# A gated attention and LoRA kernel on eight cores: another order of its first transfers and of all engines' programs

## The chip, the cores and the metric

The kernel runs as one program on the 8 cores of a Trainium2 chip. Each core has five engines with a program of their own: TensorE (PE: matmuls and transposes), VectorE (DVE), ScalarE (ACT), GpSimd (POOL) and SyncE (SP), which here issues all transfers. An engine works through its program strictly in order and waits where a semaphore has not reached its value; so an instruction that waits holds up everything behind it on its engine. The metric is the time on the device, in microseconds (us), of the slowest core.

## The reference

The input x has the form (2, 2048, 2048): two entries n, channels c and positions l. Cut to what is computed:

```python
xn  = layernorm(x, axis=-1)                      # over the 2048 positions of a row
q   = transpose(xn, (2, 0, 1))                   # per position: 2 entries of 2048 channels
prob = softmax(einsum('lnc,lmc->lnm', q, q) / c ** 0.5, axis=-1)
s   = xn + transpose(einsum('lnm,lmc->lnc', prob, q), (1, 2, 0))

base    = einsum('bsd,od->bso', xn, W_base) + b_base
weights = sparsemax(einsum('bsd,ed->bse', xn, W_router) + b_router)   # 8 experts
h       = einsum('bsd,edr->bser', xn, lora_A)                         # rank 16
g   = silu(base + einsum('bser,bse,ero->bso', h, weights, lora_B))
out = x + s * g
```

## The kernel before

**Split.** A core has one of four groups of channels and one of two halves of the positions. Its x comes as 32 tiles of 128 rows by 2048 positions, each in an "own" half (`xo`, the half whose output the core makes) and a "rest" half (`xr`). Tiles 0 to 7 are its own rows; of the other 24 only the row statistics and the dot products of the two entries are needed (pairs of tiles: `products`, `diff_squared`, `fold`, `reduce`).

**Tiles 0 to 7.** `stats(t, half)` on VectorE takes mean and variance (for some tiles ScalarE does it, `row_sums` and `row_squares`), `factors` on GpSimd makes the factor 1/sqrt, `normalise` (VectorE for tile 0, ScalarE for 1 to 7) applies it, `transposes(t, k)` on TensorE turns four blocks of 128 columns into one of three PSUM banks `tp`, `tile_hi` on ScalarE rounds them to f16 and `tile_lo` on VectorE writes the rounding error as a second f16. `tile_lo` also frees the bank: `transposes` number i waits for the `tile_lo` of number i - 3. `hidden(t)` multiplies a tile with A and the router, `hidden_out` copies that out, `mix` makes the weights of four tiles, and `mixed_transposes`, `mixed_hi`, `mixed_lo` are the same three steps for the mixed product.

**Weights.** W comes in eight blocks of 128 outputs. Their scale comes from a sum of squares (for blocks 0 and 1 a Gram matrix on TensorE, `gram`, its diagonal on VectorE, `gram_sum`, a sum on TensorE, `total`, and `block_scale` on VectorE; for later blocks `squares` on ScalarE). `weights_hi` and `weights_lo` make the two f16 parts, blocks 0 and 1 in four pieces, the others in two. A goes the same way: `gram_aug`, `gram_sum_aug`, `total_aug`, `scales(0, 2, ...)`, then `aug_hi` and `aug_lo`.

**Product.** `base(f)` makes 128 outputs for 512 rows, 16 steps of k with three matmuls each (high by high, low by high, high by low), in one of three banks `z`; `lora(f)` adds the experts' part; `gate(f)` on ScalarE is the silu. There are 16 such groups f; the first is taken tile by tile. Behind all row sums come `dots`, the softmax of two entries (`weights_of_entries`, `exponentials`), and per group `put_together`, `other_parts`, `half_s`, `times_gate`, `add_x` and `store`.

**Order.** Each engine's program is a list of such calls, written out by hand one below the other, in the functions of the engines. That list alone sets the order; the steps hold their own waits. `warm(n)` on TensorE is n matmuls of 128x256 into `z[0]` whose result nobody reads; with a semaphore it first waits for that. At the head SyncE issues a transfer of 128x8 values of x into `ex` (`touch_x`, line 349; nothing but a wait in `weights_of_entries` refers to it), A in two halves with the router, x 0 in four pieces of 256 KB (`load_first(h, part)`: h is own or rest; the first own piece raises `s_xo[0]`, the first rest piece `s_xr[0]`), then x 1, the first part of lora_B ("B", `load_b(0)`), and W 0.

Of the kernel before, what the change touches and what calls it, by code (L numbers as in the profile page):

```python
# [15 lines left out]
def build(nc, x_nat, w_t, a_t, r_t, lora_b, bias_t, b_router, x_t, out_t):  # L16
# [48 lines left out]
    with ExitStack() as ctx:  # L65
# [89 lines left out]
        s_touch = sem("s_touch")  # L155
# [154 lines left out]
        def _(sp):  # L310
# [36 lines left out]
            def touch_x():  # L347

                sp.dma_start(ex[:, 0:E], x_nat[0][:, 0:E]).then_inc(s_touch, 16)

# [41 lines left out]
            load_own(2)  # L392
            load_rest(2)
            load_w(1, 1)
            load_w(1, 0)
            load_vectors()
            load_own(3)
            load_rest(3)
            load_own(4)
            load_w(2, 0)  # L400
            load_w(2, 1)
            load_own(5)
            load_rest(5)
            load_rest(4)
            load_rest(6)
            load_b(1)
            load_own(7)
            load_own(6)
            load_own(8)
            load_w(3, 1)  # L410
            load_own(9)
            load_w(3, 0)
            load_rest(7)
            load_own(10)
            load_rest(9)
            load_own(12)
            load_w(4, 0)
            load_rest(8)
            load_own(13)
            load_own(11)  # L420
            load_rest(10)
            load_w(4, 1)
            load_rest(11)
            load_rest(12)
            load_own(15)
            load_rest(13)
            load_rest(14)
            load_own(14)
            load_own(17)
            load_own(16)  # L430
            load_rest(16)
            load_rest(15)
            load_rest(18)
            load_rest(19)
            load_rest(17)
            load_own(18)
            load_rest(21)
            load_own(19)
            load_own(21)
            load_own(20)  # L440
            load_rest(20)
            load_rest(23)
            load_rest(22)
            load_own(22)
            load_rest(26)
            load_own(23)
            load_w(5, 1)
            load_w(5, 0)
            load_rest(24)
            load_own(25)  # L450
            load_rest(25)
# [3 lines left out]
            load_rest(27)  # L455
            load_own(29)
            load_rest(28)
            load_own(30)
            load_own(28)
            load_own(31)  # L460
            load_w(6, 1)
            load_rest(29)
            load_rest(30)
            load_w(7, 1)
            load_rest(31)
            load_w(6, 0)
            load_xt(9)
            load_xt(5)
            load_xt(7)
            load_xt(8)  # L470
            load_w(7, 0)
            load_xt(6)
            load_xt(4)
            load_xt(1)
            load_xt(3)
            load_xt(2)
            load_xt(0)
            store(3)
            load_xt(11)
            load_xt(10)  # L480
            store(4)
            load_xt(14)
            load_xt(12)
            store(2)
            load_xt(13)
            store(6)
            store(7)
            store(5)
            store(1)
            store(9)  # L490
            store(0)
            load_xt(15)
            store(8)
            store(11)
            store(10)
            store(13)
            store(14)
            store(15, 0)
            store(12)
# [7 lines left out]
        def _(pool):  # L507
# [83 lines left out]
            factors(4, 1, True)  # L591
            factors(5, 1, True)
            fold(0, 1)
# [7 lines left out]
            pair_factors(7)  # L601
            pair_factors(8)
            fold(3, 1)
            pair_factors(9)
            pair_factors(10)
            fold(4, 1)
            pair_factors(11)
            fold(5, 1)
            pair_factors(12)
            pair_factors(13)  # L610
            fold(6, 1)
            pair_factors(14)
            pair_factors(15)
            put_together(0)
            fold(7, 1)
            put_together(1)
            put_together(2)
            add_x(0)
            put_together(3)
            put_together(4)  # L620
            put_together(5)
            put_together(6)
            put_together(7)
            put_together(8)
            add_x(1)
            add_x(2)
            add_x(3)
            add_x(4)
            add_x(5)
            add_x(6)  # L630
# [6 lines left out]
            put_together(15)  # L637
            add_x(9)
# [5 lines left out]
        def _(act):  # L644
# [131 lines left out]
            row_sums(1)  # L776
            lora_b_scale(0)
            tile_hi(0, 0)
            tile_hi(0, 1)
            row_squares(1)  # L780
            tile_hi(0, 2)
            tile_hi(0, 3)
            weights_hi(0, 0)
# [17 lines left out]
            hidden_out(1)  # L801
            squares(2, 1)
            tile_hi(2, 2)
            tile_hi(2, 3)
            normalise(3)
            tile_hi(3, 0)
            tile_hi(3, 1)
            weights_hi(2, 0)
            weights_hi(2, 1)
            tile_hi(3, 2)  # L810
            normalise(4)
            tile_hi(3, 3)
            hidden_out(2)
            tile_hi(4, 0)
            diff_squared(0)
            normalise(5)
            diff_squared(1)
            tile_hi(4, 1)
            tile_hi(4, 2)
            tile_hi(4, 3)  # L820
            hidden_out(3)
            tile_hi(5, 0)
            tile_hi(5, 1)
            squares(3, 0)
            normalise(6)
            lora_b_scale(1)
            squares(3, 1)
            hidden_out(4)
# [3 lines left out]
            tile_hi(6, 0)  # L832
            tile_hi(6, 1)
            tile_hi(6, 2)
            normalise(7)
            hidden_out(5)
            tile_hi(6, 3)
            tile_hi(7, 0)
# [848 lines left out]
```

## Time and profile before

| | us |
|---|---|
| median of 3 runs (lowest to highest) | 256.51 (256.38 to 256.77) |
| the profiled execution | 256.27 |
| its span, core 6 (252.1 on core 0 to 254.5) | 254.5 |
| TensorE busy | 244.8 (96%), 1702 matmuls |
| VectorE busy | 197.3 (78%) |
| ScalarE busy | 177.6 (70%) |
| GpSimd busy | 131.4 (52%) |
| moved by DMA | 52.30 MB, 206 GB/s |

The span runs from the first to the last instruction of the slowest core; the execution's own time is 1.8 longer than it. All rows below are of core 6. In the timeline, neighbours of one line are merged (x52), an engine's idle time stands in brackets with what ended it, and a matmul's duration is modelled: what counts is where the next one starts. Line numbers are those of the kernel before; names like `tp` or `xo` are tiles, `xo<-x_nat` a transfer from the input.

### The profile page before, as it was taken

The page shows a single profiled execution, that of the slowest core. Times are in us where ns is not written, and L with a number is a line of the kernel's source. Part 1 is how long each engine was busy: PE and PEld are TensorE (multiplying, and loading weights), DVE is VectorE, ACT ScalarE, POOL GpSimd, SP SyncE. Part 2 cuts the span into 40 slices and gives each one's busy share as a digit, 9 for nine tenths or more (in the row PEclk, how much of TensorE's full clock was granted, in tenths as well). Part 3 has the DMA queues.
Part 4 walks back from the last instruction along what each step waited for, and adds up shares of the span by engine and source line. Part 5 has one row for each costly group of instructions (what it writes and reads, how often), then busy time and mean ns, then how long its engine had stood idle before and what let it go on. Part 6 is the DMA issues. An engine that isn't in the chain of part 4 may idle for free.

```text
span 254.5 us, 4878 instructions; the slowest of 8 cores (252.1 to 254.5 us)
## 1 busy us (share of the span) xinstructions
PE 244.8 (96%) x1702; PEld 150.0 (59%) x1702; DVE 197.3 (78%) x373; ACT 177.6 (70%) x307; POOL 131.4 (52%) x225
## 2 busy tenths in 40 slices
PE   8389999999999999999999999999999999999994
PEld 5269999999789744444344343444344444444594
DVE  0167999999899889699897992979984377996571
ACT  2057979897777889966694799939937878235621
POOL 2020334067530513619797873574774906999900
PEclk9959999999999999999999999999999999999999
DMA  5999999994699463997869989689819600029644
GB/s 124 182 374 279 297 248 255 307 195 185 168 160 377 167 126 97 251 274 261 193 230 276 325 211 294 207 185 332 227 24 226 248 3 0 3 68 316 213 149 165
DMA packets 17880, 52.30 MB, mean 206 GB/s; under 512 B 2368, under 2 KB 3008, under 8 KB 17856
## 3 DMA queue, kind: packets, MB, share of 16 engines
q1 hardware_dynamic: 17856, 51.99, 71.9%
q8 instruction: 14, 0.23, 0.4%
q14 instruction: 10, 0.08, 0.1%
HBM read 47.79 MB, written 4.19 MB: 204 GB/s over the span
## 4 chain that ended last, share of the span: by engine, by line
PE 93%; DMA 4%; SPq 1%; DVE 0%; ACT 0%; issue 0%; DVEq 0%
PE z L1474 22%; PE z L1476 21%; PE z L1477 21%; PE hb L1359 6%; PE tp L1339 6%; PE z L1451 4%; DMA xo<-x_nat 4%; PE red L1431 3%; PE hb L1361 3%; PE z L1485 1%; PE z L1487 1%; PE z L1486 1%; PE z L1371 1%; PE tp L1477 0%; PE tp L1476 0%; PE tp L1474 0%
## 5 line engine op out<-in xcount | busy, mean ns | idle before, releaser
L1477 PE MATMUL z<-yt_hi,w_lo 128*128 128x512 f16 (+2 forms) x320 | 103.7, 334 | 0.0
L1476 PE MATMUL z<-yt_lo,w_hi 128*128 128x512 f16 (+2 forms) x320 | 103.7, 334 | 0.0
L1474 PE MATMUL z<-yt_hi,w_hi 128*128 128x512 f16 (+2 forms) x320 | 102.9, 334 | 0.0
L571 POOL TENSOR_TENSOR xo<-xo 128x1024 f32<-128x1024 f32 x16 | 37.5, 2360 | 31.3 <-DVE xo L1116 20.1
L1474 PEld LDWEIGHTS z<-yt_hi,w_hi 128*128 128x128 f16 x320 | 31.1, 99 | 28.3 <-issue 3.4
L1477 PEld LDWEIGHTS z<-yt_hi,w_lo 128*128 128x128 f16 x320 | 31.3, 98 | 25.3
L1476 PEld LDWEIGHTS z<-yt_lo,w_hi 128*128 128x128 f16 x320 | 31.3, 98 | 24.2
L535 POOL TENSOR_SCALAR ve<-mv 128x2 f32<-128x2 f32 (+1 forms) x20 | 7.2, 358 | 58.7 <-DVE mv L960 48.8
L957 DVE BATCH_NORM_STATS2 bn<-xo 128x6 f32<-128x512 f32 x48 | 30.1, 674 | 3.2 <-DMA xo<-x_nat 3.2
L957 DVE BATCH_NORM_STATS2 bn<-xr 128x6 f32<-128x512 f32 x48 | 30.3, 673 | 0.0
L1018 DVE SCALAR_TENSOR_TENSOR w_lo<-w_raw,scale,w_hi 128x1024 f16<-128x1024 f32 (+1 forms) x20 | 23.1, 1169 | 3.7 <-ACT w_hi L679 3.6
L1114 DVE SCALAR_TENSOR_TENSOR xo<-xo,rstd 128x1024 f32<-128x1024 f32 x12 | 18.8, 1571 | 8.9 <-ACT xo L733 8.9
L679 ACT ACTIVATE w_hi<-w_raw,scale 128x1024 f16<-128x1024 f32 (+1 forms) x20 | 19.0, 970 | 8.7 <-DVE scale L995 8.7
L1359 PE MATMUL hb<-a_hl,yt_hi 128*128 128x272 f16 x128 | 23.2, 279 | 0.0
L1361 PE MATMUL hb<-a_hl,yt_lo 128*128 128x136 f16 x128 | 22.8, 223 | 0.0
L733 ACT ACTIVATE xo<-xo,off,rstd 128x1024 f32<-128x1024 f32 x12 | 14.6, 1235 | 11.5 <-POOL off L557 11.5
L717 ACT ACTIVATE yt_hi<-tp 128x512 f16<-128x512 f32 x32 | 17.5, 594 | 6.4 <-PE tp L1339 6.4
L1028 DVE TENSOR_TENSOR yt_lo<-tp,yt_hi 128x512 f16<-128x512 f32 x32 | 20.4, 676 | 0.4 <-issue 0.2
L585 POOL TENSOR_TENSOR xo<-xo,xr 128x512 f32<-128x512 f32 x11 | 15.1, 1399 | 9.1 <-DVE xo L1132 9.1
L1451 PE MATMUL z<-ones 128*128 128x256 f16 x109 | 17.1, 325 | 2.5 <-DMA xo<-x_nat 1.3
L749 ACT ACTIVATE g<-z,bias,unscale 128x512 f32<-128x512 f32 (+2 forms) x17 | 12.2, 735 | 9.5 <-PE z L1487 9.5
L579 POOL TENSOR_TENSOR xo<-yt_hi,yt_lo 128x512 f32<-128x512 f16 x16 | 18.4, 1178 | 0.0
(145 smaller groups left out, 406.1 us busy)
## 6 DMA issues: line engine op xcount, KB each, us to landing
xo<-x_nat SPq DMA_DIRECT2D x31, 512.0 KB, 8.6
xr<-x_nat SPq DMA_DIRECT2D x31, 512.0 KB, 9.3
w_raw<-w_t SPq DMA_DIRECT2D x16, 512.0 KB, 9.4
xr<-x_t SPq DMA_DIRECT2D x16, 256.0 KB, 6.9
out_t<-xo SPq DMA_DIRECT2D x15, 256.0 KB, 4.1
g<-a_t SPq DMA_DIRECT2D x2, 512.0 KB, 6.5
xo<-x_nat SPq DMA_DIRECT2D x2, 256.0 KB, 11.0
xr<-x_nat SPq DMA_DIRECT2D x2, 256.0 KB, 10.8
```

Source lines behind the costliest of these rows:

```text
L571: q.tensor_tensor(second, second, first, ALU.add).then_inc(s_fold, 1)
L679: a(w_hi[:, b % WRING, part], w_raw[:, b % RAWRING, part], ACT.Copy, scale=scale[:, 2 + b:3 + b])\
L957: v.bn_stats(bn[:, slot, c, :], chunks(t, CH)[c])
L1018: v.scalar_tensor_tensor(out=w_lo[:, b % WRING, part], in0=w_raw[:, b % RAWRING, part], scalar=one, in1=w_hi[:, b % WRING, part], op0=ALU. ...
L1028: v.tensor_tensor(yt_lo[part], tp[i % TPBANKS][:, :].rearrange("p (k r) -> p k r", k=4), yt_hi[part], ALU.subtract).then_inc(s_lo, 1)
L1114: v.scalar_tensor_tensor(out=x1, in0=x1, scalar=rstd[:, one], in1=x0, op0=ALU.mult, op1=ALU.subtract)
L1359: mm(hb[:, 0:2 * AUG], yt_hi[:, k, t * P:(t + 1) * P], a_hl[:, k, :, :].rearrange("p h r -> p (h r)"), start=(k == 0), stop=False)
L1361: last = mm(hb[:, 0:AUG], yt_lo[:, k, t * P:(t + 1) * P], a_hl[:, k, 0, :], start=False, stop=(k == KB - 1))
L1451: mm(z[0][:, 0:2 * P], warm_f16[:, 0:P], warm_f16[:, :], start=True, stop=True)
L1474: mm(out, w_hi[:, w, ks], yt_hi[:, k, cols], start=(k == 0 and (start == 0 or f == GROUPS - 1)), stop=False)
L1476: mm(out, w_hi[:, w, ks], yt_lo[:, k, cols], start=False, stop=False)
L1477: mm(out, w_lo[:, w, ks], yt_hi[:, k, cols], start=False, stop=False)
```

## The change

It has three parts. The small transfer at the head is gone, with its semaphore and its wait. SyncE's first transfers now are A, the two own pieces of x 0, B, the two rest pieces, x 1 (rest first), W 0, then the own halves of tiles 2 and 4. And the lists of all five engines are in another order; what each step does is the same. On TensorE the number of warm-up matmuls goes from 109 to 103.

```diff
@@ SyncE
-            touch_x()
             load_a(1)
             load_a(0)
             load_first(0, 0)
+            load_first(0, 1)
+            load_b(0)
+            load_first(1, 0)
             load_first(1, 1)
-            load_first(0, 1)
-            load_first(1, 0)
+            load_rest(1)
             load_own(1)
-            load_rest(1)
-            load_b(0)
             load_w(0, 0)
             load_w(0, 1)
...
@@ GpSimd
             factors(4, 1, True)
+            fold(0, 1)
             factors(5, 1, True)
-            fold(0, 1)
             factors(6, 1, True)
...
@@ ScalarE
             weights_hi(0, 2)
+            hidden_out(0)
             weights_hi(0, 3)
             normalise(1)
-            hidden_out(0)
...
@@ VectorE, in weights_of_entries
                 dve.wait_ge(s_dots, 1)
-                dve.wait_ge(s_touch, 16)
@@ VectorE
             gram_sum_aug()
+            stats(0, 0)
             scales(0, 2, [64, 42])
-            stats(0, 0)
             stats(0, 1)
...
@@ TensorE
+            pe.wait_ge(s_ident, 1)
             gram_aug(0)
             gram_aug(1)
+            warm(10, s_xo[0], 16)
             total_aug()
-            warm(10, s_xo[0], 16)
-            pe.wait_ge(s_ident, 1)
             warm(12, s_xr[0], 16)
...
             lora(3)
+            total(4)
+            reduce(2)
             base(4, 6, 16)
```

VectorE's first instructions in the kernel before; `tot` to `scale` are the scales of A, `bn` and `mv` the statistics of tile 0:

```order
L964 SCALAR_TENSOR_TENSOR junk_g,ssq<-z,ident 128x128 x2
L984 TENSOR_SCALAR tot<-red 128x2
L990 TENSOR_SCALAR half_exp<-tot 128x2
L994 TENSOR_SCALAR unscale<-half_exp 128x1 x2
L995 TENSOR_SCALAR scale<-half_exp 128x2
L957 BN_STATS bn<-xo 128x6 x2
L957 BN_STATS bn<-xr 128x6 x2
L960 BN_AGGR mv<-bn 128x2
```

The same place in the changed kernel:

```order
L958 SCALAR_TENSOR_TENSOR junk_g,ssq<-z,ident 128x128 x2
L951 BN_STATS bn<-xo 128x6 x2
L978 TENSOR_SCALAR tot<-red 128x2
L984 TENSOR_SCALAR half_exp<-tot 128x2
L988 TENSOR_SCALAR unscale<-half_exp 128x1 x2
L989 TENSOR_SCALAR scale<-half_exp 128x2
L951 BN_STATS bn<-xr 128x6 x2
L954 BN_AGGR mv<-bn 128x2
```

The scales of A have moved between the two halves of the statistics of tile 0.

TensorE's first instructions in the kernel before; `z<-ones` are warm-ups, `z<-g` the Gram matrices of A, `red<-ssq,ones` total_aug, `tp` the transposes of tile 0:

```order
L1451 MATMUL z<-ones 128x256 x30
L1371 MATMUL z<-g 128x128 x17
L1395 MATMUL red<-ssq,ones 128x1
L1396 MATMUL red<-ssq,ones 128x1
L1451 MATMUL z<-ones 128x256 x52
L1339 MATMUL tp<-ident,xo 128x128 x8
L1451 MATMUL z<-ones 128x256 x3
L1339 MATMUL tp<-ident,xr 128x128 x4
```

And in the changed kernel:

```order
L1444 MATMUL z<-ones 128x256 x30
L1364 MATMUL z<-g 128x128 x17
L1444 MATMUL z<-ones 128x256 x10
L1388 MATMUL red<-ssq,ones 128x1
L1389 MATMUL red<-ssq,ones 128x1
L1444 MATMUL z<-ones 128x256 x38
L1332 MATMUL tp<-ident,xo 128x128 x8
L1332 MATMUL tp<-ident,xr 128x128 x4
L1444 MATMUL z<-ones 128x256 x7
```

total_aug has moved behind the ten warm-ups that wait for x 0, and 48 warm-ups instead of 52 stand ahead of the transposes.

ScalarE around tile 5 in the kernel before; the pairs `xo<-xo,nmr,rstd` and `xr<-xr,nmr,rstd` are a normalise, here of tile 6 (above) and tile 7 (below), `yt_hi<-tp` a tile_hi, `h_raw<-hb` a hidden_out, `hwt_hi<-tp` mixed_hi(0):

```order
L685 ACTIVATE xo<-xo,nmr,rstd 128x1024
L685 ACTIVATE xr<-xr,nmr,rstd 128x1024
L658 ACTIVATE b_pre<-b_pre,unscale 128x640
L667 ACTIVATE junk,ssq<-w_raw 128x1024
L670 ACTIVATE junk_b,ssq<-b_pre 128x128
L724 ACTIVATE h_raw<-hb 128x272
L717 ACTIVATE yt_hi<-tp 128x4x128 x2
L729 ACTIVATE hwt_hi<-tp 128x512
L717 ACTIVATE yt_hi<-tp 128x4x128 x3
L685 ACTIVATE xo<-xo,nmr,rstd 128x1024
L685 ACTIVATE xr<-xr,nmr,rstd 128x1024
```

And in the changed kernel, from the normalise of tile 6 to mixed_hi(0):

```order
L679 ACTIVATE xo<-xo,nmr,rstd 128x1024
L679 ACTIVATE xr<-xr,nmr,rstd 128x1024
L711 ACTIVATE yt_hi<-tp 128x4x128
L661 ACTIVATE junk,ssq<-w_raw 128x1024
L711 ACTIVATE yt_hi<-tp 128x4x128
L679 ACTIVATE xo<-xo,nmr,rstd 128x1024
L679 ACTIVATE xr<-xr,nmr,rstd 128x1024
L711 ACTIVATE yt_hi<-tp 128x4x128 x2
L723 ACTIVATE hwt_hi<-tp 128x512
```

All of tile 5's tile_hi now stand behind the normalise of tile 6, the last two also behind that of tile 7; lora_B's second part and block 3's second sum of squares have moved further back.

## Rows read from the trace of the kernel before

**Rows 1.** Waits of PE, whole span: who for whom, us in total, times, longest us.
```profile
PE z L1451 <- DMA xo<-x_nat: 1.3, 1, 1.3
```

**Rows 2.** Windows: stretch, us, busy us (and count) by engine, PEclk, DMA share, GB/s.
```profile
13.70:21.69 7.99, 7.99 (x53) 6.26 (x54) 5.47 (x10) 5.15 (x9) 2.12 (x6) 0.70 1.00 333
21.69:30.29 8.60, 8.60 (x96) 8.01 (x95) 7.64 (x18) 7.58 (x17) 2.40 (x8) 1.00 1.00 309
30.29:250.00 219.71, 219.71 (x1490) 129.11 (x1489) 182.35 (x336) 162.64 (x279) 125.50 (x187) 1.00 0.71 202
```

**Rows 3.** DMA issues, first 30 us: tile, queue, count, size, median us to landing.
```profile
ex<-x_nat SPq DMA_DIRECT2D x1, 4.0 KB, 1.7
b_pre<-lora_b SPq DMA_DIRECT2D x1, 192.0 KB, 9.5
```

**Rows 4.** Timeline, head: start us, us, engine, line, operation, tiles, count [idle before].
```profile
0.73 0.37 SPq L349 DMA_DIRECT2D ex<-x_nat  x1
1.15 0.89 SPq L343 DMA_DIRECT2D g<-a_t  x2
11.46 0.47 PE L1395 MATMUL red<-ssq,ones 128*128 128x1 f32 x2 [0.85 <-DVE junk_g L964]
12.39 0.16 DVE L984 TENSOR_SCALAR tot<-red 128x2 f32<-128x2 f32 x1 [0.99 <-PE red L1396]
13.19 0.40 ACT L650 ACTIVATE a_hl<-g,scale 128x128 f16<-128x128 f32 x1 [11.19 <-DVE scale L995]
13.68 0.69 DVE L957 BATCH_NORM_STATS2 bn<-xo 128x6 f32<-128x512 f32 x1 [0.52 <-DMA xo<-x_nat]
13.70 8.15 PE L1451 MATMUL z<-ones 128*128 128x256 f16 x52 [1.35 <-DMA xo<-x_nat]
16.99 0.26 DVE L960 BATCH_NORM_AGGREGATE mv<-bn 128x2 f32<-128x24 f32 x1
19.99 0.81 DVE L1009 TENSOR_SCALAR xo<-xo,mv,rstd 128x1024 f32<-128x1024 f32 x1 [1.88 <-POOL rstd L548]
21.69 1.04 PE L1339 MATMUL tp<-ident,xo 128*128 128x128 f32 x8
```

**Rows 5.** Timeline, 18 to 31 us, ACT and the start of base on PE.
```profile
18.16 1.06 ACT L696 ACTIVATE junk<-xo 128x1024 bf16<-128x1024 f32 x1 [2.12 <-DMA xr<-x_nat]
22.32 1.08 ACT L717 ACTIVATE yt_hi<-tp 128x512 f16<-128x512 f32 x2 [1.32 <-PE tp L1339]
26.37 1.06 ACT L717 ACTIVATE yt_hi<-tp 128x512 f16<-128x512 f32 x2
27.73 1.95 ACT L679 ACTIVATE w_hi<-w_raw,scale 128x512 f16<-128x512 f32 x3 [0.29 <-DVE scale L995]
29.88 0.71 ACT L679 ACTIVATE w_hi<-w_raw,scale 128x512 f16<-128x512 f32 x1
30.29 1.06 PE L1474 MATMUL z<-yt_hi,w_hi 128*128 128x128 f16 x16
```

**Rows 6.** Timeline, 59 to 77 us: folding, factors, normalisation, tiles 5 and 6.
```profile
59.52 4.68 POOL L571 TENSOR_TENSOR xo<-xo 128x1024 f32<-128x1024 f32 x2 [1.33 <-DVE xo L1109]
64.29 1.08 POOL L535 TENSOR_SCALAR ve<-mv 128x1 f32<-128x1 f32 x1
68.12 1.24 ACT L685 ACTIVATE xo<-xo,nmr,rstd 128x1024 f32<-128x1024 f32 x1 [0.83 <-POOL nmr L553]
70.40 0.81 ACT L658 ACTIVATE b_pre<-b_pre,unscale 128x640 f32<-128x640 f32 x1
73.40 1.08 ACT L717 ACTIVATE yt_hi<-tp 128x512 f16<-128x512 f32 x2
76.39 0.60 PE L1339 MATMUL tp<-ident,xr 128*128 128x128 f32 x4
```

**Rows 7.** Timeline, 115 to 123 us: third fold and its row sums on PE.
```profile
115.87 2.35 POOL L571 TENSOR_TENSOR xo<-xo 128x1024 f32<-128x1024 f32 x1 [0.19 <-ACT xo L738]
121.55 1.06 PE L1431 MATMUL red<-xo,ones 128*32 128x512 f32 x8
```

More of the change, by code:

```diff
@@ L804, in _ @@
             tile_hi(2, 3)
+            hidden_out(1)
             normalise(3)
@@ L807, in _ @@
             tile_hi(3, 1)
+            tile_hi(3, 2)
             weights_hi(2, 0)
             weights_hi(2, 1)
-            tile_hi(3, 2)
             normalise(4)
             tile_hi(3, 3)
-            hidden_out(2)
+            diff_squared(0)
+            diff_squared(1)
             tile_hi(4, 0)
-            diff_squared(0)
-            normalise(5)
-            diff_squared(1)
             tile_hi(4, 1)
             tile_hi(4, 2)
+            hidden_out(2)
             tile_hi(4, 3)
+            normalise(5)
             hidden_out(3)
+            normalise(6)
             tile_hi(5, 0)
+            squares(3, 0)
             tile_hi(5, 1)
[L824 to L828, printed above, removed]
+            normalise(7)
             tile_hi(5, 2)
@@ L834, in _ @@
             tile_hi(6, 2)
-            normalise(7)
-            hidden_out(5)
+            hidden_out(4)
             tile_hi(6, 3)
             tile_hi(7, 0)
+            tile_hi(7, 1)
+            lora_b_scale(1)
+            squares(3, 1)
+            hidden_out(5)
+            gate(0)
+            gate(1)
             hidden_out(6)
+            tile_hi(7, 2)
             diff_squared(2)
-            tile_hi(7, 1)
-            tile_hi(7, 2)
             diff_squared(3)
+            row_sums(10)
             tile_hi(7, 3)
-            gate(0)
-            hidden_out(7)
-            row_sums(10)
             row_squares(10)
             row_sums(12)
+            hidden_out(7)
+            row_squares(12)
             squares(4, 0)
             squares(4, 1)
-            row_squares(12)
             mixed_hi(1)
-            gate(1)
             entry0(4)
@@ L1148, in _ @@
             aug_lo(1)
-            aug_lo(2)
-            aug_lo(3)
             tile_lo(0, 0)
             tile_lo(0, 1)
+            tile_lo(0, 2)
+            aug_lo(2)
             gram_sum(0)
-            stats(2, 0)
+            aug_lo(3)
             block_scale(0)
-            tile_lo(0, 2)
             tile_lo(0, 3)
+            stats(4, 0)
             weights_lo(0, 0)
@@ L1161, in _ @@
             weights_lo(0, 3)
+            stats(2, 0)
             stats(2, 1)
-            stats(3, 0)
+            gram_sum(1)
             tile_lo(1, 0)
-            gram_sum(1)
             tile_lo(1, 1)
             tile_lo(1, 2)
+            block_scale(1)
             tile_lo(1, 3)
-            block_scale(1)
+            stats(3, 0)
             stats(3, 1)
@@ L1500, in _ @@
             warm(4)
-            warm(4)
             transposes(0, 0)
             transposes(0, 1)
+            transposes(0, 2)
+            warm(4)
             warm(3)
-            transposes(0, 2)
-            warm(3)
-            warm(3)
+            transposes(0, 3)
             gram(0, 0)
@@ L1512, in _ @@
             warm(3)
-            transposes(0, 3)
-            warm(3)
             total(0)
+            hidden(0)
             warm(3)
             warm(3)
-            hidden(0)
+            warm(3)
             base(0, 0, 4, tile=0, part="high")
@@ L1566, in _ @@
             base(1, 12, 16, half=1)
-            base(2, 0, 2)
             transposes(6, 0)
@@ L1570, in _ @@
             transposes(6, 2)
-            hidden(5)
+            lora(0)
+            base(2, 0, 2)
             transposes(6, 3)
@@ L1574, in _ @@
             transposes(7, 1)
+            hidden(5)
+            lora(1)
             hidden(6)
-            lora(0)
-            lora(1)
             transposes(7, 2)
```

353 lines of the change are left out of this document (173 added, 180 removed).

## The prediction, made before the changed kernel ran

> **What bounds the kernel now.** I read the waits of TensorE first. Once the first piece of x has landed, 13.7 us in, the list holds nothing more: that landing, with 1.3 us, is its last wait [rows 1]. The windows say the same: TensorE is busy for 7.99 of 7.99 us, 8.60 of 8.60 and 219.71 of 219.71 [rows 2]. A busy share could be padded, so I looked at the durations too; neither shows a hole. The end is therefore the first piece of x, plus the stretch up to the first transposes at 21.69 [rows 4], plus a constant load of matmuls. What the other engines do counts only where it makes TensorE wait, and a wait is never won back, since nothing behind it can be left out except warm-up matmuls.
>
> The first stretch is odd. TensorE runs 52 warm-ups in 7.99 us at a mean granted clock of 0.70 [rows 2, 4]: about 22 at 0.213 us (half clock, 1.2 GHz) and 30 at 0.109 us (2.4 GHz), together 7.96. The data did not need that long: VectorE starts the first normalised half at 19.99, it takes 0.81 [rows 4], so it is ready at 20.8, 0.9 us before TensorE gets there. Before, the warm-ups set the first transpose.
>
> **The touch of x.** It takes SyncE's queue at 0.73 and A is issued at 1.15 [rows 4]: everything behind moves up 0.42. I take x 0 at 13.3 instead of 13.7. Bounds: nothing if the DMA engines, not the queue, set the landing; later by 1.3 if the touch's own 1.7 us to landing [rows 3] was opening x for what follows (1.7 less the 0.4); earlier by 1.7 if its whole flight stood in the way. It is nearest to the row of the queue slot. The Trainium skill (DMA: Bandwidth & Descriptors, Anatomy of one DMA) puts some 2 us of fixed cost on a transfer whatever its size; the 1.7 us of the touch agrees, but A's issue 0.42 behind it shows the flights overlapping. By that rule, were it serial, the sum below would be 2 us less.
>
> **B ahead of x 0's second half.** B is 192 KB [rows 3]; at 333 GB/s [rows 2] that is 0.6 us. The last piece of x 0 then lands near 15.7, and VectorE will want it only at 17.1 (next part): hidden. The two pieces of the first half now follow each other, so the second is there when VectorE finishes with the first.
>
> **The scales of A behind x 0.** This is the dear edit. In the kernel before, total_aug runs at 11.46, the scales start at 12.39 and ScalarE has them at 13.19, all while TensorE and VectorE wait for x [rows 4]. Now total_aug stands behind ten warm-ups that wait for x 0, and the scales stand behind stats(0, 0). Step by step: x at 13.3; ten warm-ups at half clock 2.1, so 15.4; total_aug to scales 0.93 (11.46 to 12.39), so 16.35; the scales 0.75, so 17.1; stats(0, 1) two times 0.65 and the aggregate starts at 18.4 (before 16.99). From the aggregate to the normalising it was 3.0 (16.99 to 19.99): 21.4; the half 0.81: 22.2; first transpose at 22.25, against 21.69: **+0.6**. If the ten warm-ups ran at full clock it would be 21.2, 0.5 earlier than before on the data's side; but on TensorE's side 48 warm-ups and total_aug would still stand there. Its own work is done by about 21.7, so the data is now last.
>
> **Warm-ups.** 52 become 48 ahead of the transposes: no gain, since the data ends that stretch. Behind them 27 become 25: **-0.2**. ScalarE's half of A (aug_hi) starts at 17.25 instead of 13.19, VectorE's (aug_lo) is spread between the tiles, and the sum of W 0 on VectorE (gram_sum(0)) ends up behind aug_lo(2), at 26.85; TensorE asks for it at 26.7: **+0.15**. Base begins 8.60 - 0.2 + 0.15 behind the first transpose, at 30.8 (30.29 before [rows 5]).
>
> **The last quarter of w_hi.** From the scales (13.19) to the end of the fourth tile_hi (26.37 + 1.06) ScalarE spends 14.2 us, of which 2.12 and 1.32 are waits [rows 4, 5]: 10.8 of work. From 17.25, with about 0.6 of waiting for the transposes, it ends at 28.65. Three quarters of W 0 take 1.85 (27.73 to 29.58), then comes hidden_out(0), now ahead of the last quarter, 0.3, then b_hi 0.3 and the quarter 0.7 [rows 5]: 31.8. TensorE wants it after 12 of 16 high matmuls, at 30.8 + 0.7 = 31.5: **+0.35**. Right behind, VectorE has stats(4, 0) and both halves of stats(2) ahead of tile_lo(1, 0), which frees the bank for transposes(1, 3): ready near 36.4, asked for near 36.2, **+0.15** with a small one at tile 2. So far TensorE is 1.05 late.
>
> **Fold before factors.** GpSimd now does fold(0, 1) ahead of factors(5). Its two additions take 4.7 [rows 6] and end near 62.2 (the second needs ScalarE's diff_squared(1), done at 59.3). Factors take 3.0 to 3.8 (16.99 to 19.99; 64.29 to 68.12): those of tile 5 are there at 65.4, of tile 6 at 68.4. ScalarE then normalises tile 6 until 70.7 (2.3, from 68.12 to 70.40), does tile_hi(5, 0), squares(3, 0) and tile_hi(5, 1) in 2.1, and **normalise(7), moved ahead of tile_hi(5, 2)**, in 2.3: 75.1. In the kernel before, tile_hi(5, 2) starts at 73.40 [rows 6]. Two tile_hi and mixed_hi take 1.65, VectorE's answer 0.7: the bank of transposes(6, 2) is free at 77.4. TensorE did that at 76.39; base(2, 0, 2), six matmuls of 0.216, now comes behind it (-1.3), and it is 1.05 late: it asks at 76.15. **+1.25.** Bounds: 0 (factors back to 2.6 each and the fold a microsecond earlier), 2.4 (all of the lateness of ScalarE).
>
> **Later.** DMAs move by a few places and their landings have microseconds to spare in what I followed; the stores and additions at the end change places, but the last ones still follow base(15). I cost these at nothing; what hides them is 219.71 us of matmuls, and if one lacks the cover its price adds in full.
>
> **The sum**: 0.6 - 0.2 + 0.15 + 0.35 + 0.15 + 1.25 = 2.3 on TensorE. The profiled execution took 256.27, so 258.6; it lies 0.24 below the median of 256.51, so the forecast is 258.8.
>
> **Rivals.**
> 1. Absorbed. The middle has more slack than I give it and only the head shows: 0.6 - 0.2 + 0.15 and half of the 0.35: +0.7, 257.2. For it: zero waits before, on every stretch. Against: VectorE was already busy for most of it. Half of this case lies within no change.
> 2. The clock. TensorE now idles from its 17 sums of A until x comes, with total_aug no longer between. The row has 0.70 over the 8 us after such a gap [rows 2]. If the low clock reached the 3.4 us behind the first transpose, those would hold half the work: +1.7, 260.5. Against: ten and more warm-ups follow the same landing as before.
> 3. Another late wait on top. reduce(2) was at 121.55, 3.3 behind the end of its fold (115.87 + 2.35) [rows 7]; it now comes ahead of ten k steps of base(4), 6.5 earlier, with TensorE 2.3 late: 117.35, while the fold needs until about 117.7, more if ScalarE's row sums come first. 0.4 to 2: about 260.0.
> 4. Faster. The touch stood fully in the way, x lands at 12.0: first transpose 20.95, -0.75, warm-ups -0.2, and the later waits are absorbed: 255.5. It decides where x comes more than 0.9 earlier than before and the places above stay covered. Against: A's 1 MB ahead of x sets the landing, not the touch.
> 5. Nothing: the chains cancel, 256.5.
>
> **Chances.** Forecast 0.56, first rival 0.16, second 0.07, third 0.12, fourth 0.06, fifth 0.03. A measurement of this kernel tells about 0.2% (0.5 us). Faster: the fourth, 0.06. Within 0.2%: half of the first and the fifth, 0.11. Slower: the rest, 0.83. The likeliest case alone has 257.7 to 260.0 (term of the fold 0.3 to 2.4). The range goes from 256.8 to 261.0.
>
> **What would show it.** The last wait ahead of the transposes is for VectorE's normalised half, not for x; the aggregate of tile 0 some 5 us behind x instead of 3.3; a wait for ScalarE's w_hi inside the first base; waits for VectorE at the transposes of tile 6, and GpSimd's fold ahead of factors(5). It is wrong if TensorE again has no wait behind x, or if x lands elsewhere than 13.3, or if a wait of over 1 us stands behind 120 us.

## The result: 258.5 us, and the profile after

| | before | after |
|---|---|---|
| median, us | 256.64 (256.38 to 256.83, 4 runs) | 258.5 (258.05 to 259.02, 4 runs) |
| ratio, 95% interval | | 1.0074 (1.0056 to 1.0093) |
| profiled execution, us | 256.27 | 258.05 |
| longest span, us | 254.5, core 6 | 256.3, core 5 |

The forecast was 258.8, so the time fits. The steps behind it fit only in part. In some executions, of the kernel before too, a die has a lower granted clock and takes longer, and all ratios and all values of T and rest leave those out. The cores of the changed kernel, with span and granted clock:

```profile
core 0: 253.1 us, clock 0.993
core 1: 255.5 us, clock 0.985
core 4: 251.6 us, clock 0.991
core 5: 256.3 us, clock 0.992
```

The spread is 4.7 us (251.6 to 256.3) where before had 2.4. TensorE's waits on core 5 behind the first transposes (19 to 60 us): engine, tile and line, releaser, us in total, times, longest.

```profile
PE tp L1332 <- DVE yt_lo L1022: 2.0, 3, 1.0
PE tp L1332 <- DVE xo L1003: 0.5, 1, 0.5
PE z L1467 <- DVE w_lo L1012: 0.4, 1, 0.4
```

In the kernel before the list of TensorE ends with its wait for x, ahead of the transposes [rows 1]. The same in windows (stretch, us, busy us and count by engine, clock, DMA share, GB/s):

```profile
19.54:49.00 29.46, 26.80 (x310) 24.07 (x311) 25.69 (x51) 25.35 (x48) 9.98 (x24) 1.00 0.98 285
49.00:251.00 202.00, 202.00 (x1257) 112.05 (x1256) 165.97 (x303) 147.78 (x253) 118.83 (x171) 1.00 0.68 197
```

All the new loss lies before 49 us; behind it TensorE is busy for 202.00 of 202.00 us. The timeline of core 5 names the places (start, us, engine, line, operation, tiles, [idle before <- releaser]):

```profile
11.10 2.17 PE L1444 MATMUL z<-ones 128*128 128x256 f16 x10 [0.48 <-DMA xo<-x_nat]
13.65 0.16 DVE L978 TENSOR_SCALAR tot<-red 128x2 f32<-128x2 f32 x1 [1.03 <-PE red L1389]
15.68 0.26 DVE L954 BATCH_NORM_AGGREGATE mv<-bn 128x2 f32<-128x24 f32 x1
19.14 1.06 ACT L690 ACTIVATE junk<-xo 128x1024 bf16<-128x1024 f32 x1 [1.84 <-DMA xo<-x_nat]
19.54 1.09 PE L1332 MATMUL tp<-ident,xo 128*128 128x128 f32 x8 [0.54 <-DVE xo L1003]
22.83 0.63 PE L1332 MATMUL tp<-ident,xr 128*128 128x128 f32 x4 [0.99 <-DVE yt_lo L1022]
35.14 0.63 PE L1332 MATMUL tp<-ident,xr 128*128 128x128 f32 x4 [0.36 <-DVE yt_lo L1022]
40.38 1.29 DVE L951 BATCH_NORM_STATS2 bn<-xr 128x6 f32<-128x512 f32 x2 [1.59 <-DMA xr<-x_nat]
42.75 0.27 PE L1467 MATMUL z<-yt_hi,w_hi 128*128 128x256 f16 x1 [0.43 <-DVE w_lo L1012]
44.67 0.63 PE L1332 MATMUL tp<-ident,xr 128*128 128x128 f32 x4 [0.67 <-DVE yt_lo L1022]
```

Read from the top. x lands at 11.1; the scales follow ten warm-ups (13.65); TensorE's last wait ahead of the transposes is for VectorE's normalised half (L1003), as foretold. Then come things I had at nothing: the own half of x 1 lands at 19.1, ScalarE's row_sums(1) stands for it ahead of tile_hi(0, 0), VectorE's answer is late and transposes(0, 3) wait 0.99; the other half of x 3 lands at 40.4 and holds VectorE, then W 1's low part and transposes(2, 3). The chain of waits of core 5, the one that ends last, says it too. The second number of a DMA row is the time from issue to landing (start, us, what):

```profile
17.94 0.69 SPq L351
18.67 0.63 SPq L352
19.34 21.01 DMA xr<-x_nat
40.38 0.69 DVE bn L951
```

One measure helps from here on: T is the start of the first transposes, and "rest" is a core's span less its T. In before T is 19.4 to 21.7 on the eight cores and the rest 232.7 to 233.0, so that T alone decides which core is last. In after T is 17.9 to 20.6, **earlier** by 1.1 both in the mean and at the latest core, and the rest is 233.8 to 236.8. The slowdown is thus a head won by 1.1 and a rest lost by 1.0 on the best core and 4.0 on the worst.

The distances between TensorE's starts, against those of the same pair of instructions on a core that does not wait, say where the rest was lost. On core 5, the worst, seven waits ahead of 49 us make 3.8 of the 4.0: 1.15 at transposes(0, 3), 0.13 at total(0), 0.24 at the last quarter of w_hi, 0.53 at transposes(1, 3), 0.59 at the first product with W 1's low part, 0.84 at transposes(2, 3) and 0.29 at the sum of W 2. On core 4, the best, only the second, third and fourth are there (0.14, 0.23, 0.54). So some 0.9 is lost on every core, at places where no landing is waited for: that is the order of the engines' work. What the slow cores lose beyond it comes from landings.

### The profile page after: what moved, and what is told of

Read it like the earlier page. It is cut to its first block, busy times and chain, and to the rows that moved or that the text cites. A ratio compares the mean times of both kernels' runs of the same rounds, so it can differ in the third digit from the quotient of the medians.

```text
span 256.3 us, 4864 instructions; the slowest of 8 cores (251.6 to 256.3 us)
## 1 busy us (share of the span) xinstructions
PE 245.2 (96%) x1696; PEld 148.8 (58%) x1696; DVE 198.2 (77%) x373; ACT 178.1 (70%) x307; POOL 132.3 (52%) x225
## 4 chain that ended last, share of the span: by engine, by line
PE 81%; DMA 8%; SPq 7%; DVE 1%; issue 1%; DVEq 0%; ACT 0%
PE z L1467 21%; PE z L1469 21%; PE z L1470 20%; DMA xr<-x_nat 8%; PE hb L1352 4%; PE tp L1332 4%; PE red L1424 3%; PE hb L1354 2%; SPq L316 2%; SPq L322 2%; PE z L1478 1%; PE z L1480 1%; PE z L1479 1%; SPq L337 1%; SPq L331 1%
## 5 line engine op out<-in xcount | busy, mean ns | idle before, releaser
L565 POOL TENSOR_TENSOR xo<-xo 128x1024 f32<-128x1024 f32 x16 | 37.6, 2362 | 38.0 <-DVE xo L1102 19.4
L1107 DVE SCALAR_TENSOR_TENSOR xo<-xo,rstd 128x1024 f32<-128x1024 f32 x12 | 16.6, 1387 | 14.7 <-ACT xo L727 14.6
L1022 DVE TENSOR_TENSOR yt_lo<-tp,yt_hi 128x512 f16<-128x512 f32 x32 | 20.8, 678 | 2.6 <-ACT yt_hi L711 2.5
L573 POOL TENSOR_TENSOR xo<-yt_hi,yt_lo 128x512 f32<-128x512 f16 x16 | 22.5, 1429 | 0.0
L579 POOL TENSOR_TENSOR xo<-xo,xr 128x512 f32<-128x512 f32 x11 | 14.2, 1313 | 10.4 <-DVE xo L1125 10.4
L732 ACT ACTIVATE xo<-xo 128x1024 f32<-128x1024 f32 x16 | 16.4, 1048 | 3.5 <-DVE xo L1109 3.5
L1444 PE MATMUL z<-ones 128*128 128x256 f16 x103 | 15.8, 319 | 2.6 <-POOL ones L515 1.2
```

Source lines behind the costliest of these rows:

```text
L565: q.tensor_tensor(second, second, first, ALU.add).then_inc(s_fold, 1)
L573: q.tensor_tensor(y_place(f), yt_hi[:, ob, tokens(tb)], yt_lo[:, ob, tokens(tb)], ALU.add)\
L1022: v.tensor_tensor(yt_lo[part], tp[i % TPBANKS][:, :].rearrange("p (k r) -> p k r", k=4), yt_hi[part], ALU.subtract).then_inc(s_lo, 1)
```

## The experiments

There are twelve. T and rest are from one profiled execution of each, over the cores, with spans printed to 0.1; x is when TensorE's wait for the first quarter of x 0 ended, on the latest core that waited for it. The ratio is to the kernel before. A mean over cores is safer than a single core: which core of a pair gets its data late changes from run to run.

| kernel | ratio (95%) | x | T mean / latest | rest least / mean / most |
|---|---|---|---|---|
| before | 1 | 13.7 | 20.5 / 21.7 | 232.7 / 232.8 / 233.0 |
| after | 1.0074 (1.0056 to 1.0093) | 11.7 | 19.4 / 20.6 | 233.8 / 234.6 / 236.8 |
| before, no touch | 0.9981 (0.9968 to 0.9995) | 13.0 | 20.0 / 21.2 | 232.7 / 232.9 / 233.5 |
| same, x 0 own, own | 0.9996 (0.9973 to 1.0019) | 13.2 | 19.7 / 21.4 | 232.7 / 232.8 / 233.1 |
| same, after's first transfers | 1.0000 (0.9984 to 1.0016) | 12.1 | 19.0 / 20.4 | 233.0 / 234.1 / 235.2 |
| before, no touch, 4 warm-ups less | 0.9970 (0.9956 to 0.9983) | 13.1 | 19.7 / 20.8 | 232.7 / 233.0 / 233.8 |
| after, touch | 1.0163 (1.0123 to 1.0204) | 12.1 | 20.3 / 21.0 | 233.7 / 235.2 / 237.4 |
| after, scales early | 1.0075 (1.0058 to 1.0091) | 12.0 | 19.0 / 20.1 | 233.9 / 235.2 / 236.8 |
| after, own(1) first | 1.0110 (1.0080 to 1.0141) | 13.0 | 20.7 / 22.4 | 233.7 / 234.5 / 237.7 |
| after, two steps back | 1.0076 (1.0048 to 1.0104) | 13.0 | 19.8 / 21.9 | 234.2 / 235.3 / 238.1 |
| after, x 3 earlier | 1.0057 (1.0036 to 1.0079) | 12.0 | 19.2 / 20.5 | 233.8 / 234.5 / 235.0 |
| after, three steps back | no ratio | 13.2 | 19.5 / 20.6 | 233.7 / 234.5 / 235.5 |
| after, later loads of before | 1.0672 (1.0648 to 1.0696) | 12.0 | 19.7 / 20.6 | 242.6 / 246.5 / 250.7 |
| after, all loads of before | 1.0720 (1.0691 to 1.0750) | 13.2 | 20.7 / 22.0 | 241.7 / 247.8 / 252.5 |

### The touch, taken out and put back

```
-            touch_x()
             load_a(1)
```

> The kernel before with its small first transfer of x alone taken out (and the wait on it), every order kept. Theory (the small transfer delays all that follow it by 1.3 to 2 us, as the trace of after showed x 0 landing at 10.3 to 11.7 us where before had 11.8 to 13.7): x 0 lands by 12 us on the slowest core, the first transposes come at 20.0 to 20.5 instead of 21.7, nothing is lost behind them, and the time is 254.9 to 255.4 us. Rival A (my prediction's price of 0.42 us for it): x 0 at 13.3, time 256.2. Rival B (x 0 came earlier in after because of the order own, own, B, rest, rest and not because of the small transfer): x 0 at 13 or later, time 256.6.

```
+            touch_x()
             load_a(1)
```

> The kernel after with the small first transfer put back at the head of SP's queue, and with the wait on it where VectorE had it. Theory: x 0 lands 1.3 to 2 us later again, at 12 to 13.7, the first transposes with it, and the time is 259.8 to 260.3 us, unless the late landings of rest(3) and W 2 behind the transposes have been waited for less when the transposes start later: then 259.2. Rival A (0.42 us): 258.9. Rival B (the order of the transfers alone made x 0 early): 258.5.

Out of before it gave 0.5 us (0.1 to 0.8; 0.0019 of 256.6). Without it, on core 4, the last of the eight to get x, TensorE's wait for x and then its first transposes:

```profile
13.02 8.35 PE L1444 MATMUL z<-ones 128*128 128x256 f16 x52 [0.58 <-DMA xo<-x_nat]
21.20 1.04 PE L1332 MATMUL tp<-ident,xo 128*128 128x128 f32 x8
```

x lands at 13.0 instead of 13.7 and T follows at 21.2 (21.7): rival A's price, not the theory's. So the 2 us by which x came earlier in after are not the touch's. Put back into after it cost 2.3 us (1.0163 against 1.0074; the two intervals together allow 1.1 to 3.4), more than either rival said, and the theory's 1.3 to 1.8 lies within. The execution that was profiled, 259.26, is the fastest of six up to 262.6, so the trace shows only a part of this. In it T moved 0.9 in the mean, and the rest on the worst core grew to 237.4. On its two longest cores, 1 and 4 (the second has the 237.4), VectorE now stood until 41.95 and 41.74 for x 3:

```profile
41.95 1.29 DVE L957 BATCH_NORM_STATS2 bn<-xr 128x6 f32<-128x512 f32 x2 [2.47 <-DMA xr<-x_nat]
41.74 1.29 DVE L957 BATCH_NORM_STATS2 bn<-xr 128x6 f32<-128x512 f32 x2 [2.14 <-DMA xr<-x_nat]
```

A delay at the head of the queue moved T and this landing, which are waited for one behind the other. The Trainium skill (DMA: Bandwidth & Descriptors, Anatomy of one DMA) has some 2 us of fixed cost on a transfer that GpSimd issues. Here SyncE issues, and as a delay to what follows the runs show 0.5 in before, so the flights overlap, as A's issue 0.42 behind it had said.

### The order of the first transfers

```
 load_first(0, 0)
+load_first(0, 1)
+load_first(1, 0)
 load_first(1, 1)
-load_first(0, 1)
-load_first(1, 0)
```

> The kernel before without its small first transfer and with the four quarters of x 0 in the order own, own, other, other, all else as before. Theory (it is that order which made VectorE's first statistics start at 10.3 to 11.7 us in after; the aggregate hangs on the last quarter, and the scales of A lie ahead of the statistics in this kernel): first statistics up to 1.3 us earlier where A's scales allow, aggregate and first transposes the same within 0.3, time 256.2 as without the small transfer alone. Rival (the order is worth its 1.3 us at the first statistics): 255.0.

The next one has after's whole head: x 0 own, own, B, x 0 other, other, x 1 other, x 1 own, W 0.

> The kernel before without the small transfer and with after's first transfers on SP (x 0's two own quarters, B, x 0's two other quarters, the other half of x 1, its own half, W 0), all other orders as before. Theory: x 0 lands 1.3 to 2 us earlier as in the run without the small transfer, B's landing ahead of x 0's other half costs up to 0.3, and the own half of x 1 that lands last delays tile_hi(0, 0) by up to 1 us on the slowest core: 255.2 to 256.2 us. Rival (the order alone costs what after lost): 257.5 or more. Other rival (the order is what makes x 0 early): faster than the run with only the small transfer taken out.

Own, own is worth nothing: x at 13.2 on the latest core, as without it (13.0), where the theory had the first statistics up to 1.3 earlier, and a time within 0.2% either way. With the whole head of after x is at 12.1, so something behind x 0's first quarter made it early; the time, 1.0000, is just outside the theory's 256.2, and no rival had it. The next run, after with one swap, tells what:

```
+load_own(1)
 load_rest(1)
-load_own(1)
```

> The kernel after with the two halves of x 1 the other way round on SP: the own half ahead of the other half, as in the kernel before. Theory (the own half of x 1 lands at 19.1 us on the slowest core, ScalarE's row_sums(1) waits 1.84 us for it and holds tile_hi(0, 0), VectorE's tile_lo(0, 0) and TensorE's transposes(0, 3), 1.15 us): the own half lands 0.7 to 2 us earlier, the wait at transposes(0, 3) goes, and the slowest core gains 0.7 to 1.2 us: 257.3 to 257.9 us. Rival (the wait for rest(3), 1.6 us on VectorE, takes up what is gained): 258.4, with a longer wait at transposes(2, 3). Second rival: the other half of x 1 is what VectorE's or ScalarE's statistics need next, and nothing changes.

The first row is its core 1, the second core 1 of after:

```profile
12.98 2.32 PE L1444 MATMUL z<-ones 128*128 128x256 f16 x10 [2.63 <-DMA xo<-x_nat]
```

```profile
11.66 2.32 PE L1444 MATMUL z<-ones 128*128 128x256 f16 x10 [1.26 <-DMA xo<-x_nat]
```

No case had the time: the wait at transposes(0, 3) went, as the theory had it, but x 0 itself landed up to 1.3 us later, and the time rose to 1.011. The first rival's sign is there, on its slowest core, 7: VectorE waits for x 3 until 41.89, and TensorE loses 1.40 and 0.84 to it. What no case foresaw comes right behind. TensorE's granted clock, 1.00 from 40 to 45 us, falls to half for some 3.4 us, sixteen matmuls start about 0.21 apart instead of 0.11, and that is 1.6 more (core 7, the columns as in the windows above):

```profile
45.00:46.50 1.50, 0.83 (x8) 0.62 (x7) 1.50 (x3) 0.39 (x1) 1.25 (x4) 0.98 0.91 207
46.50:50.00 3.50, 3.50 (x19) 2.49 (x18) 3.42 (x6) 3.41 (x10) 2.08 (x3) 0.52 0.83 194
```

So its rest of 237.7 and much of the 1.011 are not the price of x's later landing alone.

The runs sort themselves by this one order. Where x 1's other half goes ahead of its own half, the latest core has x at 11.7, 12.1, 12.1, 12.0, 12.0 and 12.0 (one stray of 13.0 in the run with two steps back); where the own half goes first, at 13.0, 13.2, 13.1, 13.0, 13.2 and, with all loads of before, 13.2. The landings themselves, averaged over all eight cores, say the same: 11.0 to 11.3 in the six kernels without touch and with the other half first, 11.8 to 12.2 in the six with the own half first. A's last part landed at 8.6 to 9.0 in both groups, so it isn't A. These transfers are issued behind x 0's (on core 5 of after x 1's first half at 7.19, while x 0's first quarter, issued at 2.09, landed at 11.05). Why they matter to it no run tells.

The price is paid right after. Windows of core 1 of before:

```profile
16.00:18.00 2.00, 2.00 (x12) 1.39 (x11) 1.69 (x4) 0.36 (x2) 0.84 (x2) 0.50 1.01 329
18.00:20.00 2.00, 2.00 (x20) 1.79 (x19) 0.36 (x1) 1.97 (x3) 1.28 (x5) 0.99 1.05 385
```

The same of core 1 of after, then its neighbour, core 0, and last a window of both, core 0 above core 1:

```profile
16.00:18.00 2.00, 1.59 (x15) 1.19 (x13) 1.74 (x5) 2.00 (x4) 0.79 (x2) 1.00 0.94 150
18.00:20.00 2.00, 2.00 (x19) 1.56 (x16) 0.31 (x1) 1.05 (x2) 1.33 (x5) 1.00 0.88 209
16.00:18.00 2.00, 2.00 (x21) 1.78 (x20) 0.31 (x1) 1.24 (x3) 1.59 (x6) 1.00 0.92 313
12.00:14.00 2.00, 2.00 (x13) 1.73 (x11) 1.18 (x7) 0.04 (x1) 0.00 (x0) 0.55 1.02 414
12.00:14.00 2.00, 2.00 (x12) 1.50 (x11) 1.03 (x2) 0.00 (x0) 0.00 (x0) 0.50 1.05 395
```

The DMA engines are as busy (0.94, 0.88) but move 150 and 209 GB/s instead of 329 and 385. One core of each pair (1, 2, 5 and 7) goes through this. In the kernel with only after's head it is the same, and on core 3 ScalarE stands for x 1's own half and TensorE for W 0:

```profile
19.70 1.06 ACT L690 ACTIVATE junk<-xo 128x1024 bf16<-128x1024 f32 x1 [4.22 <-DMA xo<-x_nat]
22.12 0.63 PE L1364 MATMUL z<-w_raw 128*128 128x128 bf16 x8 [0.69 <-DMA w_raw<-w_t]
23.38 0.63 PE L1364 MATMUL z<-w_raw 128*128 128x128 bf16 x8 [0.62 <-DMA w_raw<-w_t]
```

So this head alone wins 1.0 at T in the mean (19.0 against 20.0) and loses 1.2 in the rest (234.1 against 232.9): 0.5 us slower than the touch's removal by itself (1.0000 against 0.9981, but the intervals overlap).

The Trainium skill (DMA: Bandwidth & Descriptors, Specifications) allows 358 GB/s of HBM to a core and 716 to two. Between 16 and 18 us cores 0 and 1 of after move 313 + 150 = 463 together, well below that, so by it core 1 could have kept its 329. Between 12 and 14 us they move 414 and 395 at the same time, each above the limit of one core and the two together above 716. The measurement decides: in such short stretches neither limit bounds these cores, and what slows core 1 stays open.

### The scales of A

```
+scales(0, 2, [64, 42])
 stats(0, 0)
-scales(0, 2, [64, 42])
```

and on TensorE total_aug() ahead of warm(10, s_xo[0], 16).

> The kernel after with A's scales at before's places: total_aug ahead of the ten warm-ups that wait for x 0 on TensorE, scales(0, 2) ahead of stats(0, 0) on VectorE. Theory (the order of the scales makes the aggregate come 4.1 to 5 us behind x 0 instead of 3.3): aggregate 0.8 to 1.7 us earlier, first transposes at 18.4 to 19.0 on the cores that had 19.5; of this what the transfers of tile 1 and tile 3 don't take back arrives at the end: 257.3 us (between 256.9 and 258.0). Rival (the slowest core is held by rest(3), which lands at 40.4 whatever the transposes do, so that the gain at the head is lost at the transposes of tile 2): 258.5, with longer waits of TensorE at tiles 1 and 2.

The step is real and the size right: T comes 0.4 us earlier in the mean (19.0 against 19.4) and the aggregates 0.6. The time did not move, 1.0075: the rival held. The mean rest grew by 0.6 (235.2 against 234.6), which takes the gain back. On core 5, again the longest, T is no earlier (19.60 against 19.54, as x came 0.9 later there), and VectorE waited longer for x 3:

```profile
40.89 1.29 DVE L951 BATCH_NORM_STATS2 bn<-xr 128x6 f32<-128x512 f32 x2 [2.34 <-DMA xr<-x_nat]
```

It was 1.59 in after. A landing that is waited for anyway leaves no gain to what stands ahead of it.

### Two steps at tile 1

hidden_out(0) back behind normalise(1) on ScalarE, gram_sum(1) back behind tile_lo(1, 0) on VectorE.

> The kernel after with two steps at before's places: hidden_out(0) behind normalise(1) on ScalarE (so the last quarter of W 0's high part comes first), and gram_sum(1) behind tile_lo(1, 0) on VectorE. Theory (these two make the waits of TensorE inside the first base products, 0.24 us, and at transposes(1, 3), 0.5 us, on every core): both waits go, 0.4 to 0.8 us less on every core: 257.7 to 258.1 us. Rival (the next waits behind, at 42 to 49 us on the slow cores, are for landings, and grow by what was gained): 258.5 us, with the waits at tiles 1 gone from the trace.

On core 0 of after transposes(1, 3) waited 0.53 us by the distances between TensorE's starts, and the last quarter of w_hi cost 0.24. In this run the 0.24 is gone from its place on all cores, but the wait at transposes(1, 3) is 0.55 to 0.83 and one of 0.2 follows at tile 2; the least rest is 234.2, not 233.8, and the ratio unchanged. Neither theory nor rival. It looks as if the waits are not for these steps but for the whole of ScalarE's and VectorE's work since T, so that taking one away moves it; no run shows more than that they moved. On core 1 of this run x 3 landed at 41.26, TensorE lost 1.70 and 0.84 to it, and here too the clock then fell to half, for 3.1 us and another 1.7 us of time. Together that makes its 238.1:

```profile
41.26 1.28 DVE L951 BATCH_NORM_STATS2 bn<-xr 128x6 f32<-128x512 f32 x2 [2.33 <-DMA xr<-x_nat]
43.63 0.27 PE L1467 MATMUL z<-yt_hi,w_hi 128*128 128x256 f16 x1 [1.54 <-DVE w_lo L1012]
45.55 0.79 PE L1332 MATMUL tp<-ident,xr 128*128 128x128 f32 x3 [0.67 <-DVE yt_lo L1022]
```

```profile
46.00:49.10 3.10, 3.10 (x16) 2.20 (x15) 3.02 (x5) 3.10 (x8) 1.95 (x3) 0.50 0.96 290
```

### The landing of x 3

```
 load_own(3)
+load_rest(3)
 load_own(6)
 load_vectors()
-load_rest(3)
```

> The kernel after with one transfer moved on SP: the other half of x 3 right behind its own half, ahead of own(6) and of the bias vectors. Theory (in after and in its four variants so far, the core with the longest span is one whose VectorE waited for this half until 40.2 to 41.9 us, and its span ends 215.5 to 217.2 us behind that moment; this landing sets the time): it lands 2 us earlier or more, the waits of TensorE at 42 to 46 us (0.6 and 0.84 on core 5 of after) shrink to what the undisturbed cores have, 0.2, and the time is 256.9 to 257.7 us. Rival (the first transfers, which make x 1 late, set it): 258.3 to 258.7, with the wait for rest(3) gone and that at transposes(0, 3) still there. Second rival: own(6) or W 2, now later, is waited for instead, by ScalarE's squares(2, 0) or VectorE's stats(6, 0): 258.5 or more.

No core waits for x 3 any more. VectorE's list from 19 to 50 us on core 6, which has the longest span, 255.2 us:

```profile
DVE xo L1003 <- POOL rstd L542: 1.9, 1, 1.9
DVE yt_lo L1022 <- ACT yt_hi L711: 0.3, 1, 0.3
DVE junk_g L958 <- PE z L1364: 0.2, 1, 0.2
```

The most of the rest falls from 236.8 to 235.0, and the ratio from 1.0074 to 1.0057: 0.4 us, with overlapping intervals. That is some 258.1 us, between the theory's 257.7 and the rival's 258.3, and the rival's sign is there: TensorE still loses 1.30 at transposes(0, 3) on core 7 and 0.6 on cores 1 and 2. So x 3 made the worst core of the profile, and the next core is close behind; that it made the time is not shown.

### Three steps together

x 3 earlier, own(1) first and the scales early.

> The kernel after with three things together: the other half of x 3 right behind its own half, the own half of x 1 ahead of its other half, and A's scales ahead of the statistics of x 0 on TensorE and VectorE. Theory (moved alone, each was covered by the next: early scales by the late halves of x 1 and x 3, the order of x 1 by x 3, the order of x 3 by the head; together none is left to cover): the aggregate comes 3.3 us behind x 0, no wait at transposes(0, 3), none for x 3; only the 0.25 us of W 0's last quarter, the 0.5 us at transposes(1, 3) and the tail stay: 256.7 to 257.3 us, a ratio to before of 1.000 to 1.003. Rival (what stays behind is set by the order of ScalarE's and VectorE's work around tiles 0 and 1, whatever the landings): 257.9 to 258.4, as the run with x 3 alone, with the waits at transposes(1, 3) grown to 1 us or more.

Only two times can be compared (257.5 and 259.7 us, beside 256.5 to 257.4 of before), so the time is inconclusive. The trace still counts: least rest 233.7, most 235.5. Other landings take the place: on core 2, the longest, W 1 at 34.5, with 1.2 us by the distances between starts, and on core 1, which has the 235.5, the sum of W 2 at 47.6, with 1.2 too. The theory, that nothing would be left to cover, fell.

### The loads of before under the programs of after

Only SyncE's order differs from after: from own(2) on in the first, whole in the second.

> The kernel after with before's order of SP's queue from own(2) on; the first transfers up to W 0, and all other engines, as in after. Theory (own(4) and own(6) ahead of rest(3), and W 2 behind it, make the waits at 42.8, 44.7 and 48.7 us of the slowest core, 1.7 us together): those go, the wait at transposes(0, 3) stays: 257.0 to 257.6 us. Rival (after's programs need own(4) earlier than before's order gives it, since VectorE takes stats(4, 0) ahead of stats(2, 0)): a new wait of VectorE for own(4) at 25 to 30 us, and 259 us or more.

> The kernel after with the whole order of SP's queue of before, but without the small transfer. What is left of the change is the order of the work on TensorE, VectorE, ScalarE and GpSimd. Theory (transfers make most of the loss on the slowest core, the order of the work the 0.24 and 0.52 us on all cores and some tail): 256.5 to 257.5 us. Rival (the order of the work costs it all): 258.5. Second rival as for the run with only the later loads of before: stats(4, 0) now waits for own(4), 259 or more.

Both gave the rival in which stats(4, 0) waits for own(4), and far more than "259 or more". On core 0 of the first run VectorE has stats(4, 0) in front and own(4) far behind in the queue, and TensorE stops in its first base products:

```profile
34.06 1.29 DVE L951 BATCH_NORM_STATS2 bn<-xo 128x6 f32<-128x512 f32 x2 [7.76 <-DMA xo<-x_nat]
36.15 0.27 PE L1469 MATMUL z<-yt_lo,w_hi 128*128 128x128 f16 x1 [6.33 <-DVE w_lo L1012]
```

Loads and work orders of this kernel are a matched pair. That is why after had to load own(4) early. Own(6) did not have to be ahead of x 3's other half: with the two the other way round (the landing of x 3, above) no wait grew for it.

### A version that beats both

Before without the touch and with one warm(4) less ahead of the first transposes.

> The kernel before without its small first transfer and with four warm-up products less ahead of the first transposes (26 behind the wait for the aggregate instead of 30, as after has). In the run without the small transfer the first transposes came 3.9 to 4.95 us behind the aggregate, 3.87 being what VectorE's chain needs. Theory: on cores whose TensorE ran those at half clock they come up to 0.85 us earlier, and the time is 255.4 to 255.9 us. Rival (the clock then stays low for longer behind the transposes, or the next transfers are late by as much): 256.2.

0.9970 (0.9956 to 0.9983): 0.8 us faster than before, as the theory had it, where the touch alone gave 0.5. These two intervals overlap, so what the warm-up adds is likely, not shown. T is 19.7 in the mean against 20.0, 20.8 against 21.2 at the latest.

## Why the prediction was right or wrong

- **No wait behind x in before, so a wait is never won back:** held. In every variant with before's programs and its own order of loads the rest is 232.7 to 233.8.
- **Touch, x at 13.3:** the price of 0.42 held in before (0.5 measured), but x landed at 11.7 on the latest core. The step that failed is "everything behind moves up 0.42" as the only thing that moves x: the order of x 1's halves moved it by another 0.9 to 1.5 (13.0 or 13.2 to 12.1 or 11.7). By the prediction's own sign, "if x lands elsewhere than 13.3", this step was wrong. The fourth rival had its condition (more than 0.9 earlier) for a reason it did not name, and was still wrong, as the later places were not covered.
- **B ahead of x 0's second half at nothing:** not tested alone; in after VectorE waits for a piece of that half on one core only (7), 0.3.
- **Warm-ups -0.2, sum of W 0 +0.15:** both right. Two warm-ups less are 0.22, and TensorE waits 0.13 for the sum (total(0)).
- **Scales of A:** right in mechanism. The aggregate stood 5.0 us behind x on core 1 (16.69 and 11.66) and 4.6 on core 5, the last wait was VectorE's half. +0.6 was against a T of 21.69; measured T was 20.56 at the latest, as x was early. The scales' own share is 0.4 to 0.6, but it is not in the time, as x 3 covers it.
- **Last quarter of w_hi +0.35** (its own terms add up to 0.3): 0.24 on all cores; transposes(1, 3) +0.15: 0.45 to 0.98. Both seen, the second under-sized, and neither came back as time when its steps were moved back.
- **Fold before factors, +1.25:** failed; it cost nothing. The fold ran 57.24 to 61.9, two microseconds sooner than [rows 6], and a set of factors took 2.6, so ScalarE was ready in time. This is the lower bound I had written down with its condition, though my likeliest case began at 0.3. TensorE passed transposes(6, 2) with no idle ahead (POOL, ACT, PE of core 5). Core 4, where no landing had made TensorE late, shows no wait at tile 6 either, so the term is 0 by itself and not covered by the landings:

```profile
57.24 4.68 POOL L565 TENSOR_TENSOR xo<-xo 128x1024 f32<-128x1024 f32 x2 [2.82 <-DVE xo L1102]
74.03 1.08 ACT L711 ACTIVATE yt_hi<-tp 128x512 f16<-128x512 f32 x2
76.80 0.38 PE L1332 MATMUL tp<-ident,xr 128*128 128x128 f32 x2
```

- **"DMAs ... their landings have microseconds to spare", at nothing:** failed, and this is what made after's slowest core: 1.15 for x 1, 0.59 and 0.84 for x 3, and 0.29 for W 2, 2.9 in all.
- **The sum:** 22.25 for T and 234.45 for the rest (232.75 - 0.2 + 0.15 + 0.35 + 0.15 + 1.25) gives a span of 256.7; measured 19.54 and 236.8, 256.3. T was 2.7 too late and the rest 2.3 too short: that the time came out is luck, two errors of opposite sign, one of which I should have checked, as the issue order of each load against its first reader stands in the listings.
- **Clock, late wait at reduce(2):** neither came in after; behind 49 us TensorE of core 5 waits nowhere for more than 0.14. The clock did fall in two of its variants, at another place than the second rival named: behind waits of 1.2 to 1.5 and 0.7 at tile 2, by 1.6 and 1.7 us.

## What to carry to other kernels

Where one engine has no gap, split the span at the first piece of its real work: what comes before moves with the landings, what comes after should be a constant, and any rise in it is a wait to be found. In a reordered kernel compare each load's place in its queue with its first reader before pricing any engine's steps; a landing without slack swallows what the steps before it gain, and removing it alone gains little, since the next is close behind. A good total doesn't confirm the terms: here a term of +1.25 was zero, and landings priced at zero took its place.

## What the hardware showed that I had not expected

- In this kernel a transfer's landing depends on what is issued behind it: x 0's first quarter is some 1.1 us later at the latest core when x 1's own half, instead of its other half, follows x 0 (13.0 to 13.2 against 11.7 to 12.1, one exception), and 0.5 to 1.2 in the mean of the cores. The cause is open.
- Of each pair of cores one gets its head data later: in before x 0's first quarter by 0.8 to 1.7 us, in after by only 0.4 to 0.8, but x 1's own half by 1.1 to 3.3. With after's head that core's DMA fell to 150 GB/s at a busy share of 0.94, with its neighbour at 313. Open as well.
- Waits of TensorE can cost twice. On two cores, waits of 1.24 and 0.67 us, and of 1.54 and 0.67, were followed by 3.1 to 3.4 us at half clock; on core 4 of the run with the touch, waits of 0.98 and 0.67 at the same places were not. What decides it no run tells.
- Open too: which of the changed steps make the 1.0 us by which the least rest of every kernel with after's programs exceeds 232.7 (the two that wait for own(4) lose more). Its places are known (0.54 at transposes(1, 3), 0.23 at w_hi, 0.14 at total(0)). The orders of loads that were tried without harm leave it at 233.7 or 233.8, and moving two steps back only moved it.
